# A scan-and-experts kernel: the first block's router sums move to a free bank, the carry powers move to later blocks, products are added to the prologue, and the opening tile is handled by halves

### What is the reference?

```python
# B, T = 2, 2048; width 256; 64 states
xn = layernorm(x)
u = xn @ W_in + b_in
gate = sigmoid(xn @ W_gate + b_gate)
h[t] = h[t - 1] @ A + u[t] @ Bm                 # over t
y = (h @ C.T + u @ D.T) * gate
x = x + y @ W_out + b_out
xn = layernorm(x)
e = argmax(softmax(xn @ router_w.T))            # one expert per token
x = x + square(relu(xn @ fc[e])) @ proj[e].T
```

### What does the change do?

- The router sums of block 0 go to `bank67[:, 0, :]` instead of `bank[5]` and are made before `powers_of(3, 8)`; ScalarE copies them before the copies of these powers, and it takes the high part of block 2 and the states of block 1 ahead of the sigmoid of block 0.
- The carry powers use `bank67[:, 1]` instead of `bank[2]` and run in blocks 4 to 9 instead of 2 to 7. The second `chunk_half` runs in block 3 instead of 6. The state products no longer wait for the copies of carry powers. The router's column sums move from block 7 to block 10, and what GpSimd makes of them moves behind its third piece of weights.
- ScalarE's loop over blocks 8 to 11 is written out.
- TensorE makes products of `ones` and `ident` that nothing reads: seven before the powers, one after each of the first two powers, four after the first turn and three after the second.
- VectorE makes the low part of block 0 before the statistics of block 2.
- For the opening expert tile, normalising, turning over, and the high and low parts are done for 128 tokens at a time, each half with its own semaphores; 18 idle products stand before it instead of 22, and three after each half. ScalarE copies `kept` after the high parts instead of before.

The diff, cut (new semaphores, shifted constants and unchanged context are left out):

```diff
+        def sums_of(i):
+            return bank[5] if i else bank67[:, 0, :]
+
         YCAT = bank67[:, 1, 0:D]
         YROUTE = bank67[:, 1, D:D + (KC + 1) * NE]
+
+        def half_x(h):
+            return bank[4 - h][:, :].rearrange("p (k h c) -> p k h c", h=2, c=P)[:, :, h, :]
         def wait_apart(engine, *waits):
...
                         last = pool.tensor_tensor(row, row, b_out_s[:], ALU.add)
                     last.then_inc(s_bias, 1)
                 first_weights(k)
-                if k == 1:
+                if k == 2:
                     pool.wait_ge(s_rm, 1)
                     pool.tensor_tensor(router_c[:], w_mix_s[:, :, 0:NE],
                                        router_mean[:].unsqueeze(1).to_broadcast([P, KC, NE]),
...
                                             result[:, h, :], None, bounds_check=NTOK - 1, oob_is_err=False) \
                         .then_inc(s_out, 16)
-            for h in range(2):
+            for h, done in ((0, s_in0), (1, s_in)):
                 pool.indirect_dma_start(fetched[:, h, :], None, scratch[:, :],
-                                        bass.IndirectOffsetOnAxis(ap=ids[:, h:h + 1], axis=0)).then_inc(s_in, 16)
+                                        bass.IndirectOffsetOnAxis(ap=ids[:, h:h + 1], axis=0)).then_inc(done, 16)
             pool.sem_inc(s_idc, 1)
             pool.wait_ge(s_kept, 1)
             pool.wait_ge(s_xe, 1)
...
             def chunk_half(n):
                 both = bank67[S:2 * S, n, :].rearrange("p (k two s) -> p k two s", two=2, s=S)
-                copies(5 + 6 * n, [(chunk_w[(1 - m) * S:(2 - m) * S, n * 4:(n + 1) * 4, :], both[:, :, m, :])
+                copies(5 + n, [(chunk_w[(1 - m) * S:(2 - m) * S, n * 4:(n + 1) * 4, :], both[:, :, m, :])
                                for m in range(2)])
             def carry_powers(n):
                 r = n // 2
                 if n % 2 == 0:
-                    copies(6 + n, [(carry_w[:, 3 * r + 1, :], bank[2][0:S, 0:S]),
-                                   (carry_t[:, 2 * r, :], bank[2][0:S, 2 * S:3 * S])])
+                    copies(7 + n, [(carry_w[:, 3 * r + 1, :], bank67[0:S, 1, 0:S]),
+                                   (carry_t[:, 2 * r, :], bank67[0:S, 1, 2 * S:3 * S])])
                 else:
                     pairs = [(carry_w[:, 3 * r + 2:3 * r + 4, :].rearrange("p k s -> p (k s)"),
-                              bank[2][0:S, 0:2 * S])]
+                              bank67[0:S, 1, 0:2 * S])]
                     if r < 2:
-                        pairs.append((carry_t[:, 2 * r + 1, :], bank[2][0:S, 2 * S:3 * S]))
-                    copies(6 + n + n // 5, pairs)
+                        pairs.append((carry_t[:, 2 * r + 1, :], bank67[0:S, 1, 2 * S:3 * S]))
+                    copies(7 + n, pairs)
             def high1(i, par, free):
                 act.wait_ge(s_xt, i + 1)
...
             def router_a(i):
                 act.wait_ge(s_e, i + 1)
                 act.copy(rows[:, :, bass.ds(i, 1), D:D + NE].rearrange("p b o e -> p b (o e)"),
-                         bank[5][:, 0:NB * NE].rearrange("p (b e) -> p b e", e=NE)).then_inc(s_rx, 1)
+                         sums_of(i)[:, 0:NB * NE].rearrange("p (b e) -> p b e", e=NE)).then_inc(s_rx, 1)
             def block_a(i, par, free, more=True):
...
             gate_a(0, 0, False)
             high1(1, 1, False)
             std1(1)
+            router_a(0)
             powers_of(3, 8)
+            high1(2, 0, True)
+            gate_a(1, 1, False)
             sigmoid_a(0, 0)
-            gate_a(1, 1, False)
-            high1(2, 0, True)
             sigmoid_a(1, 1)
-            router_a(0)
             router_a(1)
             std1(2)
-            for i in range(2, 8):
+            for i in range(2, L - 3):
                 block_a(i, i % 2, True)
-                if i == 2:
-                    chunk_half(0)
-                carry_powers(i - 2)
-                if i == 6:
-                    chunk_half(1)
+                if i < 4:
+                    chunk_half(i - 2)
+                if 4 <= i < 10:
+                    carry_powers(i - 4)
                 if i == 5:
                     std1(3)
-            act.wait_ge(s_yc, 1)
-            act.activation(router_mean[:], YROUTE[:, 0:NE], ACT.Copy, scale=1.0 / D).then_inc(s_rm, 1)
-            with act.Fori(4, L // 2 - 2) as q:
-                for par in range(2):
-                    block_a(q * 2 + par, par, True)
-            block_a(L - 4, 0, True)
+                if i == 10:
+                    act.wait_ge(s_yc, 1)
+                    act.activation(router_mean[:], YROUTE[:, 0:NE], ACT.Copy, scale=1.0 / D).then_inc(s_rm, 1)
             block_a(L - 3, 1, True)
             act.wait_ge(s_yc, 2)
             act.copy(w_ext[:, :, D:D + NE], YROUTE[:, 0:KC * NE].rearrange("p (m e) -> p m e", e=NE))
...
             act.wait_ge(s_ids, 1)
+            def high_half(h, turned, done):
+                act.wait_ge(turned, 1)
+                act.copy(xe_h[:, :, h * P:(h + 1) * P], half_x(h)).then_inc(done, 1)
+
+            high_half(0, s_xet0, s_xeh0)
+            high_half(1, s_xet, s_xeh)
+            act.wait_ge(s_in0, 16)
             keep(0)
-            high_x(0)
             with act.Fori(0, NE // 2 - 1) as q:
                 for par in range(2):
                     run_expert(par, q * 2 + par)
...
+            def keep_busy(count):
+                for _ in range(count):
+                    one(bank[4][:, 0:P], ones[:], ident[:])
+
+            pe.wait_ge(s_const, 3)
+            keep_busy(7)
             pe.wait_ge(s_ab, 32)
...
                 one(bank67[0:S, 1, 0:S], powers[:, L - m, :], tr).then_inc(s_pmm, 1)
             powers_of(0, 1)
+            keep_busy(1)
             powers_of(1, 2)
+            keep_busy(1)
             powers_of(2, 4)
             pe.wait_ge(s_const, 4)
...
                 t2 = carry_t[:, 2 * r, :]
-                if n:
-                    pe.wait_ge(s_pcp, 5 + n)
+                pe.wait_ge(s_pcp, 6 + n)
                 if n % 2 == 0:
-                    one(bank[2][0:S, 0:S], tr, carry_w[:, 3 * r, :])
-                    last = one(bank[2][0:S, 2 * S:3 * S], carry_w[:, 3 * r, :], tr)
+                    one(bank67[0:S, 1, 0:S], tr, carry_w[:, 3 * r, :])
+                    last = one(bank67[0:S, 1, 2 * S:3 * S], carry_w[:, 3 * r, :], tr)
                 else:
-                    last = one(bank[2][0:S, 0:2 * S], t2,
+                    last = one(bank67[0:S, 1, 0:2 * S], t2,
                                carry_w[:, 3 * r:3 * r + 2, :].rearrange("p k s -> p (k s)"))
                     if r < 2:
-                        last = one(bank[2][0:S, 2 * S:3 * S], carry_w[:, 3 * r + 1, :], t2)
+                        last = one(bank67[0:S, 1, 2 * S:3 * S], carry_w[:, 3 * r + 1, :], t2)
                 last.then_inc(s_pmm, 1)
...
-                if 3 <= nth <= 8:
-                    pe.wait_ge(s_pcp, 3 + nth + nth // 8)
...
-                    last = pe.transpose(bank[5][:, b * NE:(b + 1) * NE],
+                    last = pe.transpose(sums_of(i)[:, b * NE:(b + 1) * NE],
                                         mix[0:NE, par, b * NJ:(b + 1) * NJ], ident[0:NE, 0:NE])
...
-                pe.wait_ge(s_pcp, 5 if m < L // 4 else 11)
+                pe.wait_ge(s_pcp, 5 if m < L // 4 else 6)
                 pe.matmul(bank67[0:S, 0, 0:BC], chunk_w[:, m, :], hu[:, 2 * m, :],
...
             turn_a(0, 0, False)
+            keep_busy(4)
             turn_a(1, 1, False)
+            keep_busy(3)
             pe.wait_ge(s_split, 4)
             products_a(0, 0, 0)
+            pe.wait_ge(s_const, 9)
+            sums_a(0, 0)
             powers_of(3, 8)
             turn_a(2, 0, True)
             products_a(1, 1, 1)
             pe.wait_ge(s_pcp, 4)
-            pe.wait_ge(s_const, 9)
-            sums_a(0, 0)
             sums_a(1, 1)
             def router_sums():
...
-                if i == 2:
-                    chunk_half(0)
+                if i < 4:
+                    chunk_half(i - 2)
                 if i % 2 and i > 2:
                     chunk_pair((i - 3) // 2)
-                if i < 8:
-                    carry_powers(i - 2)
-                if i == 6:
-                    chunk_half(1)
-                if i == 7:
-                    pe.wait_ge(s_pcp, 11)
+                if 4 <= i < 10:
+                    carry_powers(i - 4)
+                if i == 10:
+                    pe.wait_ge(s_pcp, 12)
                     router_sums()
                 if i == 12:
                     output_weights()
...
-            idle(22)
+            idle(18)
             pe.wait_ge(s_ids, 1)
             pe.sem_inc(s_pj, 1)
-            turn_x(0)
-            idle(6)
+            for h, ready, done in ((0, s_xe0, s_xet0), (1, s_xe, s_xet)):
+                pe.wait_ge(ready, 1)
+                for k in range(KC):
```

(26 more changed lines are left out.)

### Where does the old version spend its time?

The page is one execution under the profiler, slowest core; times in us unless marked ns, Lnnn a source line. Parts: engine busy times, 40 slices in busy tenths (PEclk is TensorE's granted clock), DMA queues, the critical chain, the costliest instruction groups (busy, mean ns, idle before and its releaser), DMA issues.

```text
span 412.3 us, 8906 instructions
## 1 busy us (share of the span) xinstructions
PE 389.4 (94%) x2909; PEld 357.3 (87%) x2909; DVE 265.0 (64%) x552; ACT 224.1 (54%) x439; POOL 230.7 (56%) x240
## 2 busy tenths in 40 slices
PE   3879999989999899999999999999999999999994
PEld 2668789867777658999999999999999999999994
DVE  4888674346778883465667665666676566567662
ACT  2576854525444341756645857645854764575542
POOL 5084486523443243486874587864684676368444
PEclk9989999999999998999999999999999999999999
DMA  7940000000202641035161144261163125100222
GB/s 233 359 171 2 2 0 2 2 0 2 107 26 81 227 189 28 26 111 173 48 230 52 32 131 164 60 222 49 34 188 112 29 75 208 52 19 26 62 53 39
DMA packets 13766, 37.38 MB, mean 91 GB/s; under 512 B 2604, under 2 KB 8111, under 8 KB 11696
## 3 DMA queue, kind: packets, MB, share of 16 engines
q1 hardware_dynamic: 9312, 26.81, 18.3%
q0 software_dynamic: 4064, 10.20, 9.0%
q10 hardware_dynamic: 368, 0.08, 0.1%
HBM read 28.53 MB, written 9.60 MB: 92 GB/s over the span
## 4 chain that ended last, share of the span: by engine, by line
PE 84%; DVE 6%; ACT 5%; issue 2%; POOL 1%; DMA 1%; DVEq 0%; ACTq 0%; POOLq 0%
PE bank L750 24%; PE bank L752 22%; PE bank L751 22%; PE bank L755 9%; PE bank L989 2%; DVE xn L1066 1%; PE bank L797 1%; PE bank L900 1%; ACT L575 1%; DMA ab_t_s<-ab_t_dram 1%; PE bank L980 1%; PE bank L839 1%; ACT xt_h L558 1%; POOL xt_l L412 1%; DVE wh L1263 1%
## 5 line engine op out<-in xcount | busy, mean ns | idle before, releaser
L750 PE MATMUL bank<-wh,hid_l 128*128 128x256 f32 x320 | 92.1, 288 | 0.0
L750 PE MATMUL bank<-xe_h,wl 128*128 128x256 f32 x320 | 90.8, 284 | 0.0
L751 PE MATMUL bank<-xe_l,wh 128*128 128x256 f32 x320 | 90.6, 283 | 0.0
L752 PE MATMUL bank<-xe_h,wh 128*128 128x256 f32 x320 | 90.6, 283 | 0.0
L752 PE MATMUL bank<-wh,hid_h 128*128 128x256 f32 x320 | 90.5, 283 | 0.0
L751 PE MATMUL bank<-wl,hid_h 128*128 128x256 f32 x320 | 90.5, 283 | 0.0
L697 ACT ACTIVATE gate<-bank 128x512 f32<-128x512 f32 x80 | 47.7, 596 | 69.8 <-PE bank L752 69.8
L1289 DVE SCALAR_TENSOR_TENSOR bank<-bank,gate 128x512 f32<-128x512 f32 x80 | 55.9, 699 | 34.3 <-ACT gate L697 33.9
L378 POOL TENSOR_TENSOR wl<-wraw,wh 128x1024 fp32r<-128x1024 f32 x28 | 67.1, 2425 | 1.2 <-ACT wh L689 1.0
L750 PEld LDWEIGHTS bank<-xe_h,wl 128*128 128x128 f32 x320 | 61.4, 192 | 0.5 <-DVE xe_l L1282 0.4
L752 PEld LDWEIGHTS bank<-xe_h,wh 128*128 128x128 f32 x320 | 61.4, 192 | 0.0
(11 more groups left out here) (182 smaller groups left out, 731.5 us busy)
## 6 DMA issues: line engine op xcount, KB each, us to landing
wraw<-fc_dram SPq DMA_DIRECT2D x8, 1024.0 KB, 4.8
wraw<-proj_dram SPq DMA_DIRECT2D x8, 1024.0 KB, 5.1
x_rows<-rows SPq DMA_DIRECT2D x4, 1064.0 KB, 4.2
rows<-x_in_dram SPq DMA_DIRECT2D x6, 512.0 KB, 8.7
rows<-x_in_dram SPq DMA_DIRECT2D x4, 256.0 KB, 4.1
fetched<-x_rows,id_in POOLq DMA_INDIRECT x42
out_dram<-gate,id_out POOLq DMA_INDIRECT x40
place_s<-place_dram SPq DMA_DIRECT2D x1, 264.0 KB, 6.4
```

Source lines behind the costliest of these rows:

```text
L750: pe.matmul(dst, lhs[1], rhs[0], start=start, stop=False)
L751: pe.matmul(dst, lhs[0], rhs[1], start=False, stop=False)
L752: return pe.matmul(dst, lhs[0], rhs[0], start=False, stop=stop)
```

### How fast was the old version?

| what | value |
|---|---|
| time, median of 3 | 413.82 us (413.34 to 414.55) |
| the profiled execution: its own time | 413.99 us |
| the profiled execution: its span | 412.3 us |
| TensorE busy | 389.4 us, 94% |
| VectorE, GpSimd, ScalarE busy | 265.0, 230.7, 224.1 us |
| mean granted TensorE clock | 0.99 |
| share of TensorE in the chain that ended last | 84% |

### What was expected?

TensorE's own queue was taken to bound the kernel nearly everywhere. The terms 1.9 + 1.2 + 0.9 + 1.0 - 0.8 + 1.0 gave 5.2 us of gain, so 408.6 us, range 406.4 to 411.6.

### Faster or slower?

Run time stayed within half a per cent, down by 0.43%.

The changed kernel takes 412.15 us (median of 22 runs) against 413.57 us for the kernel before (22 runs); the ratio is 0.9957, with a 95% interval of 0.994 to 0.9974. So it is faster, by 1.4 us in the medians and 1.8 us by the ratio, where 5.2 us had been forecast, and its time lies above the range of 406.4 to 411.6 us.

What follows compares the result with a forecast made beforehand.

Steps and rivals of the forecast that it cites:

- the wait that was removed: Prologue: TensorE's 2.51 us wait for ScalarE's copy of block 0's router sums goes; 1.9 us counted as gain.
- The prologue: First ten products, 0.21 us apart: idle products make them start fast, the earlier low part starts them earlier; 1.0 us gain.
- The wait for the carry power: Prologue: TensorE's later wait of 1.17 us for a carry power's copy goes; the whole 1.17 us counted as gain.
- The half-clock stretch: The 14 products from 28.8 us, at half clock: the drop shrinks or goes without idle time ahead; 0.9 us gain.
- VectorE's limit: Early blocks: VectorE, busy 12.59 of 16.20 us with extra statistics work, may cap the gain; 0.8 us taken off.
- The opening tile: Opening expert tile: four fewer idle products of 0.30 us and copies by halves start expert products about 1.0 us earlier.
- nothing later gives the gain back: After the prologue, blocks and opening tile: the 5.2 us gain is kept, since TensorE stays the limit.

### Why was the prediction right in direction and wrong in size?

The time fell from 413.57 to 412.15 us, ratio 0.9957 (0.994 to 0.9974). The forecast was 408.6 us, with 5.2 us to be gained; it had the direction right and the size too large.

**The main cause: the wait that was removed lay beside a chain of ScalarE that was as long.** The prediction took 1.9 us for TensorE's wait of 2.51 us for the copy of block 0's router sums. It had named ScalarE's table load, sigmoids and statistics of the same stretch, but charged only 0.6 us for them; this is the step that failed. In the kernel before ScalarE was busy from the copy of the powers at 16.95 us to the states of block 2 at 24.37 us, but for 0.39 us. These states were written at 24.83 us, 0.48 us before TensorE came to the sums of block 2 at 25.31. From these rows I estimate that no more than about 0.9 us (0.39 + 0.48) could be gained at these sums, as long as that chain began when it did and held the same work. In the changed kernel it is busy without a gap from 18.73 to 25.47 us, two table loads of 1.28 us among the work. TensorE's wait turned into one of 1.16 us at block 2, whose sums came 0.76 us later than before (26.07 against 25.31).

With only block 0's router sums moved in the kernel before, the ratio was 0.9987 (0.9963 to 1.0012), no gain that can be measured, and in the trace the sums of every block from block 3 on came 0.3 us earlier: 0.3 us where 1.9 had been counted. In that execution block 0's last product ended 1.0 us later than before, because TensorE was slow for longer at the start, so the 0.3 us may stand for up to 1.3 us, not for 1.9. With ScalarE's square roots moved ahead of its sigmoids in the changed kernel, which takes two table loads out, the wait at block 2 was gone, but the sums came only 0.37 us earlier, as VectorE's rows then held TensorE for 0.93 us; the kernel took 411.84 us. With the idle products of the prologue out as well it took 409.92 us, ratio 0.9891 (0.9845 to 0.9936). The Trainium skill, page "ScalarE: Activation LUTs", section "What ACT_TABLE_LOAD costs", puts a table load at about 1283 ns. The trace agrees: 1.28 us each.

**The prologue: mis-sized in sign.** The prediction gave 1.0 us for idle products that have block 0's products start fast, and for its low part made earlier, and counted nothing for the idle products' own time. The products did start fast, 0.12 us apart, but late: seven idle ones are fourteen matmuls and took 3.36 us, and in the changed kernel block 0's first product began at 14.98 us instead of 12.41, and its last ended at 17.4 instead of 15.8 us. That also pushed back the copy of the powers from 16.95 to 18.73 us, with which ScalarE's chain begins. Without the idle products the copy came at 18.34 us and the changed kernel took 411.49 us, ratio 0.9935 (0.9913 to 0.9956). Put alone into the kernel before they gave 1.0008 (0.9972 to 1.0043). So their cost is seen in the traces, 0.4 us at the sums of the first blocks in the changed kernel and 1.7 us in the kernel before, while in the times it is not told from none. It is smaller than their length because block 0's products were slow until 16.6 us in the trace of the changed kernel without them.

**The wait for the carry power: gone as predicted, its price not isolated.** The prediction counted the whole wait of 1.17 us before block 3 as gain, as the carry powers move to later blocks. It is gone, and block 3 starts 0.74 us earlier (28.03 against 28.77) although the sums before it are 0.76 us late. Part of that is work moved to later blocks, not removed, and no run made this change alone. In two kernels that kept the old carry powers, and whose half-clock stretch came earlier, the wait was 0.31 us, so 1.17 us was not a fixed price.

**The half-clock stretch: wrong.** The prediction gave 0.9 us for a shorter stretch at half clock once the idle time ahead of it was gone. The stretch of about 3.3 us stayed, 28.3 to 31.5 us, with matmuls 0.21 us apart instead of 0.12. TensorE's idle time, which was meant to go, had come back at another place; that it is the cause was not shown. In each of the eight traces one such stretch came in the first 50 us, either between 23 and 32 or between 43 and 50 us. Each began during an idle time of TensorE of over 1 us or within 2.5 us of its end; not every such idle time had a stretch behind it. A stretch costs more than was counted for it: the changed kernel took 5.81 us from the sums of block 2 to those of block 3 with it, and 4.00 us in the trace with the square roots moved, where it came later.

**VectorE's limit: right in kind, its size not isolated.** The prediction took 0.8 us off because VectorE might hold the blocks. In the changed kernel TensorE waits 1.41 us for the normalised rows of block 8, a wait that the kernel before did not have; the rows stand behind another table load, for the square roots of blocks 8 to 15, and beside GpSimd's weights. It took back little in the one trace that lets it be told apart: with the square roots moved, the lead over the changed kernel was 2.16 us at the sums of block 6, 1.79 us when the rows of block 8 were there (44.06 against 45.85), and 0.59 us at the sums of block 7. The wait took back 0.4 us and the next 1.2 us went where the half-clock stretch had moved to.

**The opening tile: right in kind, 0.4 instead of 1.0 us.** The prediction counted 1.0 us for four idle products fewer and for work by halves. From the slot numbers, which start the fetch, to the first expert product it took 7.86 instead of 8.28 us. That is not clear of the clock: the old tile took 7.56 us in an execution whose granted clock stayed at 1.00 there, and 8.54 us in another with a half-clock stretch, while the new one took 7.83 to 7.87 us in four executions, each with such a stretch. Four idle products were dropped from the queue, but 18 were left, which held TensorE until 163.3 us although the first half had been ready at 161.4. With 12 it took 7.15 us, in one execution. The rest is the fetch: the second half arrives as late as both did before, 4.76 against 4.74 us after the slot numbers.

Summed up by the traces, the changed kernel was 0.97 us ahead after the last block of the first pass and 1.71 us ahead at the first expert product, and it kept that to the end (410.6 against 412.3 us of span). That nothing later gives the gain back was right.

### What carries over to other kernels?

Before a wait is counted as gain, follow the engine it waits for to the next place where the two meet: if that engine has been busy throughout, the wait only moves. Idle products that keep an engine busy stand in its queue like any other; count their number of matmuls and see whether the work behind them was ready. Before a lead seen in the middle of a trace is put down to an edit, see whether a half-clock stretch only moved: here such a lead was 1.8 us at one block, and most of it was lost again five blocks later. And where one engine switches between two function tables, the order of its calls can be worth more than a bank: moving one call and dropping the idle products gave 2.2 us between medians here, more than the change itself, though the trace accounts for only 0.9 of it and each of the two alone gave 0.3 and 0.7 us.

### What did the runs show of the hardware?

TensorE's rate in the prologue did not follow the granted clock of the profile. The clock read 1.00 from the start, yet matmuls with 256 columns came 0.21 us apart, the spacing of the half-clock stretch (1.2 GHz), and 0.12 us apart later (2.4 GHz). The fast rate began at about 14.5 us in the kernel before, 14.6 us in the changed one, where idle products had filled TensorE from 2.84 us on, and at 16 to 16.6 us in three kernels without them. The Trainium skill, page "TensorE: Matmul & The Clock Gate", section "What's actually happening", says that the array is slow by default and that activity releases it. The order slow, then fast agrees; that more activity makes it fast sooner is borne out against those three kernels and not against the one with 14.5 us.

VectorE's normalisation took longer beside one of GpSimd's long operations. Two of its calls for one block took 0.70 us together in quiet stretches and 2.32 us in the changed kernel beside GpSimd's split of weights. They ended shortly after GpSimd's operation, which ended at 45.32 us (VectorE's timeline, then GpSimd's):

```profile
39.69 0.70 DVE L1088 TENSOR_SCALAR xn<-rows,mv,rstd 128x256 f32<-128x256 f32 x2
...
43.47 2.32 DVE L1088 TENSOR_SCALAR xn<-rows,mv,rstd 128x256 f32<-128x256 f32 x2
```

```profile
42.96 2.36 POOL L382 TENSOR_TENSOR wl<-wraw,wh 128x1024 fp32r<-128x1024 f32 x1
```

The Trainium skill, page "SBUF — State Buffer", section "SBUF: two separate sides", says that VectorE, in some of its operations, and GpSimd share a pair of ports under an exclusive lock which is held for a whole instruction. The end at 45.79 us, 0.47 us after GpSimd's, fits that; no run here took the lock apart from other causes.
